# Two decoder layers on eight cores: scores in 64-row strips, expert outputs summed by VectorE, the sampling index moved to VectorE, maxima subtracted by GpSimd

## The edit

- Scores: the contraction is cut in two strips of 64 rows, and each sequence has 64 columns of the array, so that four products have each a quarter of it. Half as many expanded keys and queries are written, and for a1 and a2 the keys are expanded by VectorE from PSUM. The strips' results lie in two banks, for a1 too.
- a1: the down and up projections of keys and values are multiplied together once at the start, and a tile takes both from its input directly.
- a2: the mask is a minimum with a precomputed limit that also moves the scores to SBUF; the maxima are taken there, and GpSimd subtracts them, as it did for a0.
- g0: the index is computed by VectorE, rounding by adding and subtracting a large constant; ScalarE makes both distances.
- f1: TensorE multiplies the ungated input by all eight experts' weights into two banks, and VectorE multiplies by the gates and sums from PSUM.
- The scheduler has other costs (now two for a step: the time that it takes and the time until its result is there), hops between engines and offsets, and gives banks out in another order.

```diff
-                  ("a1_lat", PE, ["a1_xTc"], "M a1_lat"), ("a1_latc", ACTE, ["a1_lat"]),
-                  ("a1_qk", PE, ["a1_latc"], "M a1_qk"), ("a1_kbd", ACTE, ["a1_qk"])]
+                  ("a1_q", PE, ["a1_xTc"], "M a1_q"), ("a1_qc", ACTE, ["a1_q"]),
+                  ("a1_k", PE, ["a1_xTc"], "M a1_k"), ("a1_kbd", DVE, ["a1_k"])]
     else:
         steps += [("a2_xT", PE, [before], "M a2_xT"), ("a2_xTc", ACTE, ["a2_xT"]),
-                  ("a2_qk", PE, ["a2_xTc"], "M a2_qk"), ("a2_kbd", ACTE, ["a2_qk"])]
-    v_needs = {"a0": [], "a1": ["a1_latc"], "a2": ["a0_norm", "c_xTc"]}[l]
+                  ("a2_q", PE, ["a2_xTc"], "M a2_q"), ("a2_qm", ACTE, ["a2_q"]),
+                  ("a2_k", PE, ["c_xTc", "f0_add"], "M a2_k"), ("a2_kbd", DVE, ["a2_k"])]
+    v_needs = {"a0": [], "a1": ["a1_xTc"], "a2": ["a0_norm", "c_xTc"]}[l]
...
-              (f"{l}_s", PE, [f"{l}_kbd"] + (["a0_qm"] if l == "a0" else []), *([] if l == "a0" else ["M a1_s" if wide else "S a2_s"])),
-              (f"{l}_shift", DVE, [f"{l}_s"]),
-              *([("a0_sub", POOL, ["a0_shift"])] if l == "a0" else []),
-              (f"{l}_exp", ACTE, ["a0_sub" if l == "a0" else f"{l}_shift"]),
+              (f"{l}_s", PE, [f"{l}_kbd", "a1_qc" if wide else f"{l}_qm"], *([] if l == "a0" else [f"S {l}_s"])),
+              *([("a1_shift", DVE, ["a1_s"])] if wide else
+                [(f"{l}_lift", DVE, [f"{l}_s"]), (f"{l}_max", DVE, [f"{l}_lift"]), (f"{l}_sub", POOL, [f"{l}_max"])]),
+              (f"{l}_exp", ACTE, ["a1_shift" if wide else f"{l}_sub"]),
...
-    ("g0_index", POOL, ["g0_pos"]),
+    ("g0_index", DVE, ["g0_pos"]),
...
-    *[s for c in range(2) for s in (
-        (f"f1_xe{c}", POOL, ["f1_gates"]), (f"f1_eT{c}", PE, [f"f1_xe{c}"], f"M f1_eT{c}"), (f"f1_eTc{c}", ACTE, [f"f1_eT{c}"]))],
-    ("f1_o", PE, ["f1_gTc", "f1_eTc0", "f1_eTc1"], "M f1_o"),
-    ("f1_add", DVE, ["f1_o"]), ("f1_rstd", POOL, ["f1_add"]), ("f1_x", ACTE, ["f1_rstd"]),
+    ("f1_gT", PE, ["f1_gates"], "M f1_gT"), ("f1_gTc", ACTE, ["f1_gT"]), ("f1_o", PE, ["f1_gTc"], "M f1_o"),
+    ("f1_y", PE, ["f1_rank"], "S f1_y"), ("f1_mix", DVE, ["f1_y", "f1_gates"]),
+    ("f1_add", DVE, ["f1_o", "f1_mix"]), ("f1_rstd", POOL, ["f1_add"]), ("f1_x", ACTE, ["f1_rstd"]),
...
-                    for c in range(2 if l == "a1" else 4):
-                        for b in range(2):
-                            lhs = (qk_sb if l == "a1" else qm)[t][:, c, b * S:(b + 1) * S]
-                            rhs = (kbd_wide[t][:, c, b] if l == "a1" else kbd[t][:, 0, b]).rearrange("p h r -> p (h r)")
-                            mm = pe.matmul(ps[b * S:(b + 1) * S, c * 256:(c + 1) * 256], lhs, rhs, start=(l != "a0"),
-                                           stop=(l != "a0" or c % 2 == 1))
+                    for c in range(2):
+                        for strip, rows in on_partition_halves():
+                            for b, r in on_partition_halves():
+                                if l == "a1":
+                                    at = strip * UNITS + c * P
+                                    pe_in = q_wide[t][rows, c, r], kbd_wide[t][rows, c, :, r]
+                                else:
+                                    at = strip * UNITS + c * 256
+                                    pe_in = qm[t][rows, c, r], kbd[t][rows, :, r]
+                                mm = pe.matmul(ps[r, at:at + (P if l == "a1" else 256)], *pe_in, start=(l != "a0"),
+                                               stop=(l != "a0" or c == 1))
...
+                def down_and_up(_):
+                    pe.wait_ge(*done("w_downc", 0))
+                    pe.wait_ge(*emptied("w_up", 0))
+                    ps, full = slot("w_up", 0), filled("w_up", 0)[0]
+                    pe.matmul(ps[:, 0:2 * P], w_down[:, :], W["a1_wk"], start=True, stop=True)
+                    pe.matmul(ps[:, 2 * P:4 * P], w_down[:, :], W["a1_wv"], start=True, stop=True).then_inc(full, 1)
...
                 def expert_outputs(t):
                     weights(pe, 4)
+                    pe.wait_ge(*done("f1_xTc", t))
+                    for half in range(2):
+                        pe.wait_ge(*emptied("f1_y", t, half))
+                    ps, full = slot("f1_y", t), filled("f1_y", t)[0]
+                    for half in range(2):
+                        at = slice(half * UNITS, (half + 1) * UNITS)
+                        mm = pe.matmul(ps[:, at], xT[t], W["f1_w"][:, at], start=True, stop=True)
+                    mm.then_inc(full, 1)
+                def gated_biases(t):
+                    weights(pe, 4)
                     pe.wait_ge(*done("f1_gTc", t))
-                    for c in range(2):
-                        pe.wait_ge(*done(f"f1_eTc{c}", t))
                     pe.wait_ge(*emptied("f1_o", t))
                     ps, full = slot("f1_o", t), filled("f1_o", t)[0]
-                    for i in range(E):
-                        pe.matmul(ps[:, 0:D], gated_T[t][:, i, :], W["f1_w"][:, i * D:(i + 1) * D], start=(i == 0), stop=False)
-                    pe.matmul(ps[:, 0:D], latT[t][0:E, :], W["f1_b"], start=False, stop=True).then_inc(full, 1)
+                    pe.matmul(ps[:, 0:D], latT[t][0:E, :], W["f1_b"], start=True, stop=True).then_inc(full, 1)
...
-                    src = k_own[:, t].rearrange("p (b r) -> p b r", b=2)
                     for h in range(4):
-                        ins = act.activation(kbd[t][:, 0, :, h, :], src, ACT.Copy, scale=W["within4"][:, h:h + 1])
+                        ins = act.activation(kbd[t][:, h, :], k_own[:, t], ACT.Copy, scale=W["within4"][:, h:h + 1])
                     ins.then_inc(did["a0_kbd"], 1)
-                def qk_wide(t):
-                    weights(act, 1)
-                    act.wait_ge(*filled("a1_qk", t))
-                    ps = slot("a1_qk", t)
-                    act.copy(qk_sb[t][:, 0:2, :].rearrange("p c q -> p (c q)"), ps[:, 0:2 * P])
-                    for c in range(2):
-                        src = ps[:, (2 + c) * P:(3 + c) * P].rearrange("p (b r) -> p b r", b=2)
-                        for h in range(4):
-                            ins = act.activation(kbd_wide[t][:, c, :, h, :], src, ACT.Copy, scale=W["group4"][:, h:h + 1])
-                    ins.then_inc(did["a1_kbd"], 1)
-                def qk(t):
-                    act.wait_ge(*filled("a2_qk", t))
-                    ps = slot("a2_qk", t)
+                def queries_wide(t):
+                    act.wait_ge(*filled("a1_q", t))
+                    ps = slot("a1_q", t)
+                    act.copy(q_wide[t].rearrange("p c q -> p (c q)"), ps[:, 0:2 * P]).then_inc(did["a1_qc"], 1)
+                def masked_queries(t):
+                    act.wait_ge(*filled("a2_q", t))
+                    ps = slot("a2_q", t)
                     act.wait_ge(*done("w_bias", 0))
...
-                    ins.then_inc(did["a2_kbd"], 1)
...
+                    for m in range(2):
+                        ins = act.activation(qm[t][:, m, :], ps[:, 0:P], ACT.Identity, scale=half2[:, m:m + 1],
+                                             bias=a2_bqm[:, m:m + 1])
+                    ins.then_inc(did["a2_qm"], 1)
...
-                    act.activation(dist[t], dist[t], ACT.Abs).then_inc(did["g0_abs"], 1)
+                    act.wait_ge(*done("w_zero", 0))
+                    act.activation(dist[t][:, 1, :], dist[t][:, 0, :], ACT.Abs, bias=mhalf[:, :])
+                    act.activation(dist[t][:, 0, :], dist[t][:, 0, :], ACT.Abs, scale=-1.0, bias=mhalf[:, :]).then_inc(did["g0_abs"], 1)
...
+                def keys_wide(t):
+                    dve.wait_ge(*filled("a1_k", t))
+                    dve.wait_ge(*done("w_half", 0))
+                    src = slot("a1_k", t)[:, 0:2 * P].rearrange("p (c q) -> p c q", c=2)
+                    dve.tensor_tensor(kbd_wide[t], spread(src, 2, 2), spread(spread(half2[:, :], 1, 2), 3, P),
+                                      ALU.mult).then_inc(did["a1_kbd"], 1)
...
+                def keys_by_head(t):
+                    dve.wait_ge(*filled("a2_k", t))
+                    dve.wait_ge(*done("f0_add", t))
+                    weights(dve, 1)
+                    weights(dve, 4)
+                    src = slot("a2_k", t)[:, 0:P]
+                    dve.scalar_tensor_tensor(out=kbd[t], in0=spread(src, 1, 4), scalar=W["a2_bk"], in1=spread(W["within4"], 2, P),
+                                             op0=ALU.add, op1=ALU.mult).then_inc(did["a2_kbd"], 1)
...
+                def lift_scores(l, t):
                     dve.wait_ge(*filled(f"{l}_s", t))
                     ps = slot(f"{l}_s", t)
                     if l == "a0":
                         for c in ("r_ca", "r_cb"):
                             dve.wait_ge(*done(c, ROUNDS - 1))
-                        link(dve.tensor_tensor(pr, src, pr, ALU.add))
-                        src = pr
-                    if l == "a2":
```

(141 more changed lines are left out.)

218 lines of the change are left out of this document (92 added, 126 removed), and 118 rows, old and new, of tables (COST, DEFER, READ_BY).

## The computation

```python
q, k, v = heads(x @ Wq + bq), heads(x @ Wk + bk), heads(x @ Wv + bv)          # layer 0 self-attention, 16 heads of 8
scores = (q k^T + rel_q + rel_k) / sqrt(8);  ctx = softmax(scores) @ v        # relative-position terms from dist_emb
x = layernorm(x + layernorm(ctx @ Wo + bo + x))

loc_x = mod(ref + Woff(q) + loc, len - 1)                                     # layer 0 sampled attention, 5 points a head
ix = ((loc_x / 63 * 2) * 64 - 1) / 2;  x0 = floor(ix);  dx = ix - x0          # 64 keys a sequence
sk, sv = 0.5 * ((1 - dx) * K[x0] + dx * K[x0 + 1]), ... V ...
x = layernorm(x + softmax(q sk^T / sqrt(8)) sv @ Wo + bo)

x = layernorm(x + sum_e gate[e] * (gelu(x @ w1[e] + b1) @ w2[e] + b2))        # 8 experts, top 2

kv = x @ Wkv_down.T;  k, v = kv @ Wk_up.T, kv @ Wv_up.T                       # layer 1 self-attention, 8 heads of 32
x = layernorm(x + softmax(q k^T / sqrt(32)) v @ Wo.T)

scores = where(mask == 0, -1e9, q k^T / sqrt(8))                              # layer 1 cross-attention, 16 heads of 8
x = layernorm(x + softmax(scores) v @ Wo.T + bo)

w = max(softmax(max(x @ gate_W + gate_b, 1e-4)), 0.1), top 2, normalised      # layer 1 experts, 8
x = layernorm(x + sum_e w[e] * (x @ expert_W[e] + expert_b[e]) / 2)
```

## Baseline

| | before |
|---|---|
| time, median of 3 | 394.64 us (394.22 to 394.77) |
| profiled execution: its slowest core's span | 393.2 us (all cores 383.6 to 393.2) |
| TensorE busy | 328.7 us, 84% |
| VectorE busy | 253.2 us, 64% |
| ScalarE busy | 273.0 us, 69% |
| GpSimd busy | 243.7 us, 62% |
| chain that ended last, by engine | TensorE 30%, GpSimd 20%, VectorE 19%, ScalarE 17%, issue 11% |
| turning f1's gated inputs (line 1019) | 64 records on TensorE, 9.9 us |
| multiplying f1's inputs by the gates (line 1716) | 16 on GpSimd, 16.4 us |

### Profiler output for the unedited kernel

One profiled execution on the slowest core, in us unless ns is written; L12 is line 12 of the kernel. 1 busy time (PEld: TensorE's weight loads), 2 busy tenths in 40 slices (PEclk: granted clock), 3 DMA queues, 4 the chain that ended last, 5 costly groups with the idle time before them and its releaser, 6 DMA issues.

```text
span 393.2 us, 13677 instructions; the slowest of 8 cores (383.6 to 393.2 us)
## 1 busy us (share of the span) xinstructions
PE 328.7 (84%) x5346; PEld 263.7 (67%) x5346; DVE 253.2 (64%) x675; ACT 273.0 (69%) x721; POOL 243.7 (62%) x488
## 2 busy tenths in 40 slices
PE   3975998988888859297899889999798899898884
PEld 2754666776767748186788767776676667686773
DVE  2533479877546955654686565878985766879641
ACT  2333666664986756549788997998888999675532
POOL 3680156788889687866958864665325324737882
PEclk9998999999999997869599995999999999999989
DMA  6034300020100010100103000000000000000000
GB/s 165 29 105 145 106 3 2 12 70 2 43 5 3 4 41 2 42 3 3 41 2 84 3 3 2 3 3 2 2 3 2 2 2 2 0 16 3 15 9 18
DMA packets 11095, 9.80 MB, mean 25 GB/s; under 512 B 1145, under 2 KB 10441, under 8 KB 10906
## 3 DMA queue, kind: packets, MB, share of 16 engines
q1 hardware_dynamic: 11034, 8.94, 8.0%
HBM read 5.29 MB, written 0.52 MB: 15 GB/s over the span
## 4 chain that ended last, share of the span: by engine, by line
PE 30%; POOL 20%; DVE 19%; ACT 17%; issue 11%; DMA 1%; POOLq 0%; SPq 0%; DVEq 0%; ACTq 0%
PE banks L961 4%; PE banks L745 4%; POOL rstd L1659 3%; PE banks L1030 2%; POOL arena L1706 2%; DVE rmax L1397 2%; ACT arena L1226 2%; PE banks L726 2%; ACT x L1178 2%; ACT slab L1232 2%; PE banks L946 2%; ACT slab L1135 2%; DVE mix L1482 2%; DVE stat L1417 1%; PE banks L839 1%
## 5 line engine op out<-in xcount | busy, mean ns | idle before, releaser
L1226 ACT ACTIVATE arena<-banks 128x512 bf16<-128x512 f32 x80 | 44.2, 605 | 8.2 <-PE banks L946 7.3
L1658 POOL TENSOR_SCALAR rstd<-mv 128x1 f32<-128x1 f32 x56 | 12.7, 227 | 57.1 <-DVE mv L1418 54.7
L961 PE MATMUL banks<-arena 128*64 128x64 bf16 x1920 | 40.5, 202 | 8.8 <-issue 3.9
L961 PEld LDWEIGHTS banks<-arena 128*64 128x64 bf16 x1920 | 37.6, 117 | 13.1 <-issue 11.1
L839 PE MATMUL banks<-slab 128*64 128x256 f32 x320 | 39.8, 385 | 2.6 <-ACT slab L1135 1.2
L1178 ACT ACTIVATE x<-hbuf,mv,rstd 128x128 f32<-128x128 f32 x48 | 24.0, 503 | 17.8 <-POOL mv L1663 17.4
L1232 ACT COPY slab<-banks 128x320 f32<-128x320 f32 x64 | 26.2, 437 | 12.7 <-PE banks L961 11.7
L1659 POOL TENSOR_TENSOR rstd<-rstd,mhalf 128x1 f32<-128x1 f32 x56 | 32.2, 574 | 4.7
L839 PEld LDWEIGHTS banks<-slab 128*64 128x64 f32 x320 | 22.1, 136 | 12.9 <-issue 2.3
L946 PE MATMUL banks<-arena,spread 81*128 81x128 f16 x320 | 26.5, 232 | 3.1 <-ACT arena L1214 1.4
L1706 POOL TENSOR_TENSOR arena<-slab,hbuf 128x640 f32<-128x640 f32 x16 | 24.1, 1528 | 8.0 <-ACT slab L1232 7.9
(11 more groups left out here) (237 smaller groups left out, 929.6 us busy)
## 6 DMA issues: line engine op xcount, KB each, us to landing
arena<-arena SPq DMA_DIRECT2D x16, 96.0 KB
arena<-arena SPq DMA_DIRECT2D x16, 94.5 KB
pack<-in_pack SPq DMA_DIRECT2D x1, 1378.0 KB, 7.8
pack<-in_pack SPq DMA_DIRECT2D x1, 969.0 KB, 4.7
pack<-in_pack SPq DMA_DIRECT2D x1, 568.5 KB, 5.5
x<-in_x SPq DMA_DIRECT2D x1, 512.0 KB, 5.4
slab<-in_ctx SPq DMA_DIRECT2D x1, 512.0 KB, 7.5
out<-x SPq DMA_DIRECT2D x8, 64.0 KB, 1.5
```

Source lines behind the costliest of these rows:

```text
L961: mm = pe.matmul(ps[b * S:(b + 1) * S, k * 64:(k + 1) * 64], onehot[t][:, n % 4 * NK + k, b * S:(b + 1) * S], rhs, start=(part == 0), stop ...
L1226: act.activation(onehot[t][:, at:at + 4, :].rearrange("p n q -> p (n q)"), ps, ACT.Relu).then_inc(did[f"g0_hot{u}"], 1)
```

## Timing with the edit

Faster: a run takes 7.2% less time than it did.

| | before | after |
|---|---|---|
| time, median of 4 | 394.70 us (394.22 to 395.97) | 366.94 us (364.62 to 367.72) |
| ratio | | 0.9278, 95% interval 0.9222 to 0.9335 |

The ratios of the later runs are each to the kernel before as it ran beside them (medians 394.9 to 395.9 us).

A forecast was written before the change was run, and what follows sets the result against it. From 200 to 340 us ScalarE (busy 125 us of 140) and TensorE (127) were taken to bound the kernel. Gains of 19 us there, 8 from the index chain and 8 in the last tiles sum to 35: 359 us, between 345 and 374.

The forecast's parts named there:

- VectorE has room there: From 200 to 340 us: VectorE, busy 101 of 140 us, could take added work; over the kernel it goes from 253 to about 287 us.
- The strips: From 200 to 340 us: TensorE drops about 15 us and ScalarE over 30, for 19 us gained.
- The scores: Score products on TensorE, 39.8 us: with 64-row strips four overlap where two did, about halving it, 20 us less.
- 49 forecast: ScalarE's lost work: about 40 us of key and query copies, some 9 us more of the last stage's transposed inputs.
- The index: Sampling index, before the 200 to 340 us stretch: the shorter chain gives 8 us; VectorE takes about 15 us of work.
- The last stage: Last tiles, which run their gating, transposes and products nearly alone: 8 us gained; two 512-column products per tile cost 14 us.
- The way to the other side: Strips don't overlap, and VectorE, in order and holding score and expert banks, stalls TensorE: about 400 us; slower given 0.04.

## Looking back

### Why the prediction was right, and which terms were wrong

The prediction was 359 us with a range of 345 to 374; measured were 366.94 us after 394.70. Direction and range held. One step failed and several terms were mis-sized, and that the time lay so near the sum is in part luck. The main cause of the gain is that two sets of work left the pipeline: the score strips' (ScalarE's key and query copies, part of the score products' time) and the sampling index's on GpSimd. Taken out one after the other, each time with the order laid out anew, they brought 19.8 and 21.9 us, and the last stage's gated inputs and transposes 3.5. The main cause of why it was not more is VectorE: a kernel with these savings and none of VectorE's new work took 348.5 us, so the changed kernel gives back about 18 us. In the changed kernel TensorE, ScalarE and GpSimd are busy about as long as in that one (299.0 against 295.8, 230.7 against 232.5, 184.6 against 185.2 us), and VectorE is busy 295.6 us against 247.0. (The two also differ in the granted clock, 0.918 to 0.935 against 0.936 to 0.962 over the cores, and in how they use the banks and what GpSimd does, so the 18 is not VectorE's to the last us; the next point bears it out.)

- "VectorE has room there" was the step that failed. The sum priced VectorE's new work (253 to about 287 us) and then gave it no term. VectorE's busy time rose to 295.6 us, was 100 of the 110 us from 200 to 310, and VectorE stood for 44% of the chain, 19% before. With its busy time 17 us less (maxima over half rows, four experts in the sum) the changed kernel took 356.2 us, 10 us less. TensorE still counts as well: with parts of its products left out, by which its busy time fell 8 us, the kernel took 362.4 us, 5 us less.
- The strips: 19 us were forecast for the stretch from 200 to 340 us, and 19.8 measured for the whole kernel, with VectorE's share of the work left out; two of the terms under it were too large. The scores were to lose 20 us and lost 14.5: four-way overlap gave 25.3 us for 39.8, not half, or 152 ns for a product of 256 columns (19.5 us for 128) against 249. The Trainium skill's page "TensorEngine Tiling (Array Packing)", section "Theoretical Speedup", gives up to 2x for a dimension of 64 or less. Here the second tiling, of the rows, gave 1.6x, which lies within that. ScalarE lost 42 us of 49 forecast: the rows of a2's query and key copies, 15.1 and 15.3 us, were added up, but these copies overlap in time and cover 23.3 us together.
- The index: 8 us forecast, 21.9 measured when 13 of its small GpSimd operations a tile (17 in all, not 19) were left out on top of the strips' savings. The forecast took it for a shorter wait in one stage, and looked for the scarce engines from 200 us on only. From 100 to 200 us GpSimd was the busiest engine of the kernel before, 77.8 us to TensorE's 76.9 (the last and the first of the five busy times):

```profile
100.00:200.00 100.00, 76.91 (x1758) 66.30 (x1755) 61.88 (x162) 71.25 (x185) 77.83 (x150) 0.86 0.07 18
```

  With the strips' savings alone it was still 79.1 us there, with the index's too 63.5, and TensorE's work in these 100 us rose from 78.6 to 84.3 us and ScalarE's from 70.2 to 80.5. Which wait this released is not shown: ScalarE's wait for the layer norms' scale, which GpSimd makes, stayed (19.3 us in total, then 20.5). On VectorE the index took about 25 us, not 15, so much of this gain was paid for.
- The last stage: 8 us forecast, 3.5 measured and not clear of the intervals. The expert sum took 21.0 us of VectorE, not 18. The two expert products a tile took 19.8 us in all, not 14; by the price per column of the products that they replace (17.6 us for as many columns) they should have been put at 17.6. In the last tiles they ran at the lower clock, 3.7 us a tile against 2.4.
- The way to the other side was strips that don't overlap, and VectorE stalling TensorE. The first did not come about. The second did in part, as a smaller gain.
- Nothing in the prediction asked about the order of steps. With the strips' savings made in the old order (31 us of ScalarE's busy time gone, 8 of TensorE's) the kernel took 394.6 us, and with 13 of the index's operations gone (42 us of GpSimd's) 393.9: no gain. The new order with the old work took 395.1 us. Only both together moved the time, and the change has both. The sum came near the result because the change lays its order out from its own costs, and because a missing loss of 18 us and a last stage 4.5 us too large were in good part made up by a gain of the index 14 us too small.

### What to carry to other kernels

Where every engine follows a list fixed ahead of time, work removed from a busy engine can bring nothing until the list is laid out anew, and a new list alone can bring nothing either, as both did here: judge both together. An engine with room before the change is not free: add the new work to its busy time, set it against the span that you forecast, and give it a term of its own: here VectorE at 82% busy cost time. Look for the busiest engine in each stretch and not only over the span: many short operations on GpSimd, the busiest from 100 to 200 us, were worth as much as the copies and products of the two busiest engines. And before rows are added up, look whether their instructions overlap in time.

### What the runs showed of the hardware

Some of VectorE's operations from SBUF to SBUF stood still behind GpSimd. In the changed kernel line 1473, the second of two operations of a0's inner layer norm, takes 351 to 352 ns in six tiles, and 2.37 and 1.51 us in the two others. VectorE, then GpSimd, on one core (timeline: start, us, engine, line, operation):

```profile
110.72 0.35 DVE L1470 SCALAR_TENSOR_TENSOR hbuf<-hbuf,mv,pack 128x128 f32<-128x128 f32 x1
111.10 2.37 DVE L1473 SCALAR_TENSOR_TENSOR hbuf<-hbuf,rstd,x 128x128 f32<-128x128 f32 x1
```

```profile
110.88 2.44 POOL L1777 TENSOR_TENSOR arena<-slab,mix 128x1280 f32<-128x1280 f32 x1 [0.39 <-DVE mix L1581]
```

The first finished in 0.35 us although the long GpSimd operation began 0.16 us after it; the second began 0.22 us behind that start and ended 0.15 us after GpSimd did. The Trainium skill's page "SBUF — State Buffer", section "SBUF: two separate sides", says that of a VectorE operation with two inputs in SBUF and a GpSimd operation that reads SBUF, whichever starts first keeps the port pair that they share for the whole instruction, and the other waits; the trace agrees here. The means of L1473 and L1470 together went from 684 ns before to 1,359 ns, 5.4 us over the tiles. Operations with one input tensor stood still too: L1544, the first of the index operations, has a median of 266 ns and a longest of 1.40 us, which began at 102.39 us under a GpSimd operation of 128x640 and ended at 103.79, 0.06 us after it.

The granted clock took back part of what was saved. The expert products at the end ran at 0.52, close to the lower of the two levels (1.2 of 2.4 GHz), after a stretch from 340.0 to 345.4 us in which TensorE was busy for 1.9 us and waited 3.1 us at once for the last tile's normalised input. The window of the last of them, and the durations of all of them (min, median, max ns; each product of 512 columns is recorded as two):

```profile
350.60:355.10 4.50, 4.50 (x7) 1.71 (x7) 4.14 (x20) 0.46 (x1) 2.37 (x7) 0.52 0.01 2
```

```profile
L1050 PE MATMUL banks<-pack,xT x32: 590/594/1222, 272.2 to 354.0; 128*128 128x512 f32 x32
```

The mean clock of the 8 cores ran from 0.918 to 0.935 in the changed kernel, where before it was 0.941 to 0.959; so part of the TensorE time saved came back as slower products. The transposes of the softmax's results, 160 records of one shape in both kernels, took 279 ns each before and 299 ns after. Less TensorE work does not by itself mean a lower clock: the kernel with the strips' and the index's savings, a new order and nothing added has TensorE busy for 301.6 us at 0.948 to 0.973. What lowered it in the changed kernel is not shown.
